# Layer norm of an eight-core transformer block: normalised halves on VectorE take the mean directly, and two halves change engines

**Profile.** How to read it: one execution, slowest core, us unless ns; L and a number is a source line. 1 busy time by engine, 2 the same in 40 slices (tenths; PEclk the granted TensorE clock), 3 DMA queues, 4 the chain that set the end, 5 groups by cost and what they waited for, 6 DMA issues and landing times.

```text
span 289.8 us, 6099 instructions; the slowest of 8 cores (281.4 to 289.8 us)
## 1 busy us (share of the span) xinstructions
PE 263.2 (91%) x2085; PEld 172.0 (59%) x2085; DVE 216.5 (75%) x546; ACT 167.3 (58%) x262; POOL 169.8 (59%) x211
## 2 busy tenths in 40 slices
PE   8689669899999998999999999999999998978992
PEld 3257446675645454646666657566447666447892
DVE  6315332599988979978989876988994996586955
ACT  1034313441379837497667877627897767743870
POOL 4237703886365865653868557776884676746521
PEclk9799988999999999999999999999999999999998
DMA  5989976212501733511710351263153112000004
GB/s 115 137 68 222 87 58 159 61 42 84 147 3 37 208 76 113 161 45 40 201 28 20 98 158 42 60 184 114 35 148 93 46 43 75 3 1 2 0 3 144
DMA packets 19668, 24.35 MB, mean 84 GB/s; under 512 B 6853, under 2 KB 11030, under 8 KB 19638
## 3 DMA queue, kind: packets, MB, share of 16 engines
q1 hardware_dynamic: 17910, 19.64, 25.1%
q0 software_dynamic: 768, 2.75, 9.6%
q10 hardware_dynamic: 960, 1.57, 2.1%
HBM read 7.17 MB, written 2.20 MB: 32 GB/s over the span
## 4 chain that ended last, share of the span: by engine, by line
PE 49%; DMA 17%; DVE 14%; POOL 6%; issue 5%; ACT 4%; SPq 3%; ACTq 0%; POOLq 0%; DVEq 0%
DMA emb<-in_table,row_id 8%; PE ps_pv L465 7%; DMA inv_dram<-inv_sums 5%; PE ps_L L575 4%; PE ps_C L498 3%; DMA inv_rows<-inv_dram 3%; PE ps_L L520 3%; PE ps_A L498 3%; DVE ps_C L859 3%; PE ps_pv L594 3%; DVE ps_B L859 2%; PE ps_B L451 2%; PE ps_A L451 2%; DVE ps_A L859 2%; ACT probs L653 2%
## 5 line engine op out<-in xcount | busy, mean ns | idle before, releaser
L1010 POOL TENSOR_SCALAR_AFFINE_SELECT probs<-probs 128x512 f32<-128x512 f32 x64 | 41.3, 654 | 41.6 <-ACT probs L653 34.6
L465 PE MATMUL ps_pv<-probs,vx 128*17 128x128 f32 (+3 forms) x512 | 43.2, 437 | 0.5 <-POOL probs L1010 0.4
L653 ACT ACTIVATE probs<-ps_A 128x1024 f32<-128x1024 f32 (+2 forms) x34 | 30.1, 884 | 8.1 <-PE ps_A L451 7.9
L859 DVE CUSTOM_DVE_ANT_0 ps_C<-ps_C,cst 128x512 f32<-128x512 f32 (+1 forms) x52 | 31.5, 645 | 4.0 <-PE ps_C L434 3.9
L653 ACT ACTIVATE probs<-ps_B 128x1024 f32<-128x1024 f32 (+2 forms) x33 | 29.3, 887 | 7.3 <-PE ps_B L451 6.5
L653 ACT ACTIVATE probs<-ps_C 128x1024 f32<-128x1024 f32 (+2 forms) x29 | 25.3, 871 | 10.6 <-PE ps_C L451 7.2
L859 DVE CUSTOM_DVE_ANT_0 ps_B<-ps_B,cst 128x512 f32<-128x512 f32 (+1 forms) x44 | 27.5, 664 | 1.8 <-PE ps_B L434 1.3
L1018 POOL DMA_INDIRECT emb<-in_table,row_id x16 | 16.3, 1017 | 18.0 <-PE ps_B L486 8.2
L859 DVE CUSTOM_DVE_ANT_0 ps_A<-ps_A,cst 128x384 f32<-128x384 f32 (+1 forms) x32 | 18.9, 632 | 2.4 <-PE ps_A L434 2.3
L840 DVE BATCH_NORM_STATS2 ln_stats<-h 128x6 f32<-128x256 f32 x28 | 10.4, 411 | 13.5 <-ACT h L680 13.5
L465 PEld LDWEIGHTS ps_pv<-probs,vx 128*17 128x17 f32 x512 | 10.1, 96 | 17.4 <-issue 8.3
(11 more groups left out here) (356 smaller groups left out, 704.0 us busy)
## 6 DMA issues: line engine op xcount, KB each, us to landing
qs<-qk_hi SPq DMA_DIRECT2D x28, 128.0 KB, 2.5
ks<-qk_hi SPq DMA_DIRECT2D x28, 128.0 KB, 2.6
ks<-qk_lo SPq DMA_DIRECT2D x14, 128.0 KB, 2.4
qs<-qk_lo SPq DMA_DIRECT2D x14, 128.0 KB, 2.5
y<-y_raw SPq DMA_DIRECT2D x48, 32.0 KB
inv_rows<-inv_dram SPq DMA_DIRECT2D x12, 128.0 KB
out_h<-gate SPq DMA_DIRECT2D x6, 256.0 KB, 2.3
probs<-in_w_qkv SPq DMA_DIRECT2D x1, 768.0 KB
```

The lines of the kernel that those rows point to most:

```text
L465: mm = pe.matmul(ps_pv[32 * hd:32 * hd + D + 1, P * sbk:T], vx[par][:, sbk, HG * g + hd, :], probs[sbk][:, hd % 2, hd // 2, :], start=(sbk ...
L653: act.activation(to, src, ACT.Exp, scale=SCALE).then_inc(emptied[SLOT[item, key]], 1)
L859: dve.tensor_tensor_reduce(out=src, in0=src, in1=mask[:, T - width:T], scale=1.0, scalar=LOWEST, op0=ALU.add, op1=ALU.max, accum_out=rowma ...
L1010: pool.affine_select(out=diag, in_=diag, compare_op=ALU.is_ge, fill=0.0, base=0, pattern=[[0, HG], [1, P]], channel_multiplier=-1).then_in ...
```

**Starting point.**

| what | value |
|---|---|
| median of 3 runs | 290.25 us (288.27 to 290.54) |
| span of the profiled execution, core 5 | 289.8 us |
| spans of the eight cores | 281.4 to 289.8 us |
| mean granted clock of TensorE, median of the dies | 0.990 and 0.993 of full speed |
| TensorE, matmuls | 263.2 us busy, 91% of the span |
| VectorE | 216.5 us, 75% |
| ScalarE | 167.3 us, 58% |
| GpSimd | 169.8 us, 59% |

**Task.**

```python
h = embedding(x)                     # three tables, each with its projection to 256 channels
n = layernorm(h)                     # (h - mean) / sqrt(var + 1e-5), over the channels
q, k = rope(n @ wq.T + bq), rope(n @ wk.T + bk)           # 16 heads of 16
y = softmax(causal(q @ k.T / 4)) @ (n @ wv.T + bv)
h = h + y @ wp.T + bp
n = layernorm(h)
p = previous_token(n)
r = sigmoid((mu_r * n + (1 - mu_r) * p) @ W_r.T)
k = relu((mu_k * n + (1 - mu_k) * p) @ W_k.T) ** 2
out = h + r * (k @ W_v.T)
```

**Patch.** Where VectorE normalises, it computes (x - mean)*rstd from the mean itself and waits for the reciprocal standard deviation only; GpSimd leaves out the two shift instructions of such a half. A half that ScalarE normalises keeps its shifts, and the waits on them are counted anew. Two halves go from ScalarE's list to VectorE's: `n11.0`, which is put between `s11.0` and `x0.0`, and `n20.3`, which is put between `s20.3` and `p1.3`. The seven other halves of the ScalarE list and the seven of VectorE's stay where they are.

In the lists (the rest of them is as it was):

```diff
     "act": (
-        ... E0.1 n11.0 E1.1 E2.1 x1.0 v0.0 ...
+        ... E0.1 E1.1 E2.1 x1.0 v0.0 ...
-        ... rh1.2 n20.3 z0.3 kh0.2 r0.2 z1.3 ...
+        ... rh1.2 z0.3 kh0.2 r0.2 z1.3 ...
     "dve": (
-        ... s10.0 n10.0 wqkv.0 s11.0 x0.0 x1.0 ...
+        ... s10.0 n10.0 wqkv.0 s11.0 n11.0 x0.0 x1.0 ...
-        ... p0.3 s20.3 p1.3 s21.3 n21.3 mix0.3 mm0.3 ...
+        ... p0.3 s20.3 n20.3 p1.3 s21.3 n21.3 mix0.3 mm0.3 ...
```

In the code:

```diff
+def centred_first(item, key):
+    return ("n" + item[1:], key) in ORDER["dve"]
+
+def shifts(item, key):
+    scaled = [unit for unit in ORDER["pool"] if len(unit[0]) == 3 and unit[0][:2] == "p" + item[1] and not centred_first(*unit)]
+    return 2 * scaled.index(("p" + item[1:], key)) + 2
...
-            engine.wait_ge(ln_shift[j], TB * b + 2 * u + 2)
+            if centred_first(item, b):
+                engine.wait_ge(ln_rstd[j], 2 * b + u + 1)
+            else:
+                engine.wait_ge(ln_shift[j], shifts(item, b))
...
-                    step = engine.tensor_scalar(to[:, tb, :], x[:, tb, :], rstd, shift, ALU.mult, ALU.add)
+                    step = engine.tensor_scalar(to[:, tb, :], x[:, tb, :], ln[j]["mv"][:, tb, 0:1], rstd, ALU.subtract, ALU.mult)
...
                 pool.tensor_tensor(rstd, ln[j]["var"][:, half], minus_half[:, half], ALU.pow).then_inc(ln_rstd[j], 1)
+                if centred_first(item, b):
+                    return
```

**Effect.** New time over old: 1.006, so slower.

| what | before | after |
|---|---|---|
| median of 20 runs | 290.47 us (287.53 to 302.29) | 291.52 us (289.88 to 294.68) |
| ratio after to before, 95% interval | | 1.006 (1.0036 to 1.0085) |
| profiled execution: its own time, and span of the slowest core | no own time; 289.8 us (core 5) | 289.88 us; 288.1 us (core 0) |
| spans of the eight cores | 281.4 to 289.8 us | 284.1 to 288.1 us |
| VectorE busy | 216.5 us | 217.9 us |

The changed kernel is slower by 0.6%, that is 1.7 us of 290.5, with an interval of 1.0 to 2.5 us. The ratio goes by the fast runs alone, as some executions of either kernel are in a slower state; the two medians, over all 20 runs each, lie 1.05 us apart, a ratio of 1.0036. The two profiled spans point the other way, 288.1 against 289.8 us, and say nothing on that: they are one execution each, and the cores of one execution lie up to 8.4 us apart.

What follows compares the result with a forecast made beforehand. It took the head as bound by the embedding gather, the middle by TensorE's attention, and the tail as deciding, through VectorE's list and then TensorE: 290.25 + 1.4 - 0.2 = 291.4 us, range 288.8 to 293.6.

Steps and rivals of the forecast that it cites:

- likeliest class: Whole kernel: time within 1% of before, chance 0.79; faster by over 1% had 0.07, slower by over 1% 0.14.
- The delay of the second half: Tail: n20.3's wait ahead of p1.3 makes n21.3 start 1.4 us later, at 268.3 instead of 266.91.
- The first term: Tail: p1.3 starts 2.0 us later on VectorE, at about 265.4 instead of 263.37.
- moves by as much: Tail: the difference step behind n21.3 on VectorE moves by the same 1.4 us, from 267.74 to about 269.2.
- The path to the end: Tail: TensorE's last gate matmul, at 271.27, hangs on the difference step, so the end moves by 1.4 us.
- lost gain: Tail: the earlier transpose n20.3 might give is lost, behind a matmul needing the bank ps_L that p1.3 empties; no size.
- The head: Start of the kernel: moving n11.0 costs zero, as it and the later low part fall under the embedding gather.
- The middle: Between head and tail: the shifts that fall away give 0 to -0.3 us, TensorE being busy with attention.
- The way to the other side: Nine VectorE halves each save 0.6 us, 5.4 us less the 1.4 us: 286.2 us; faster by over 1% had 0.07.

**Why the prediction was right, and where its sizes were off.**

The main cause of the slower time is the place of one item: on VectorE the normalisation of the last sequence's first half (`n20.3`) stands ahead of the addition that starts the second half and holds it up by 1.87 us, 1.14 us of them idle, waiting for GpSimd's reciprocal, and most of the rest its own work. TensorE waits 1.26 us for that addition to empty the bank (ps_L) that its next matmuls write, and its transposes of the first half, ScalarE's copy of them and the matmuls behind come 1.0 us later, and the end with them. With that half alone put back on ScalarE the difference step, at which the two halves meet, starts at 6.03 us after the first addition (`p0.3`) instead of 7.09, in every core's trace. The eight cores' mean span then falls by 1.15 us and the time by 0.45%, with intervals that overlap. With the half kept on VectorE but put behind the second statistics the step starts at 5.52 us. So it is the place in the list, and not the work, that costs.

- **The time and the direction.** Forecast were 291.4 us and half a per cent more, measured 291.52 us and 0.6% (0.36 to 0.85%). The range and the likeliest class held. That the two times lie 0.1 us apart is in part luck: the tail was worth 1.0 to 1.2 us and not 1.4, the 0.2 us of gain in the middle didn't show, and what makes up for both is not explained.
- **The delay of the second half.** The prediction had the second addition 2.0 us late, the second statistics and the second reciprocal as late, and 0.6 us given back by the missing shifts, 1.4 us in sum. Measured were 1.87 us, 1.82 us at the second reciprocal, and 1.22 us at the second normalisation. The mechanism is as it said. The first term was 0.15 us too large: it put the addition behind the normalisation's full 0.73 us and a gap, where it started 0.65 us after the normalisation did.
- **The step that failed is "moves by as much".** The difference step moved by 1.04 us and not by 1.22 or 1.4. Before the change it stood behind ScalarE's copy of the transposed first half, which ended at 267.71 us, 0.03 us ahead of it, while VectorE was free about 0.2 us earlier. With the second half back on ScalarE and without shifts the second normalisation starts 0.6 us earlier, at 4.60 us, and the step still starts at 6.03 us, after 0.69 us of waiting for that copy. A delay of the normalisation counts only beyond that slack.
- **The path to the end was another one.** The prediction let TensorE's gate matmul hang on the difference step. It moved by 1.02 us, and VectorE's last instruction by 1.0 us (1.16 us in the mean of the cores), but the operand that it starts with was ready about 1.25 us ahead of it, before and after. It stood behind matmuls of sequence 2, and these waited for GpSimd, which waited for an item that stands behind the same copy in ScalarE's list. The copy came 1.02 us later because the transposes did. The wait for the bank, which the prediction took for a lost gain only, is thus what carried the cost. No run moved an item of this path alone, so that it binds is read from the rows and not shown by an edit.
- **The lost gain.** That the transposes of the first half come no earlier held; they came 1.06 us later. TensorE's list has them behind the matmuls that wait for the bank.
- **The head.** The prediction had the first moved half (`n11.0`) cost nothing, under the gather of embedding rows. The low part behind it came 1.0 us later. Putting that half back changed neither the tail nor, by more than their spread over the cores, the start of the attention matmuls. With it put back, the time was 0.33% above that of the kernel with only the second half back, which is what the tail gives. The kernel with only the second half back took 0.01% more than the one with no half moved in one comparison and 0.29% more in another, both inside the intervals. So no cost of it is shown.
- **The middle.** It had put 0 to -0.3 us on the shifts that fall away, and with the mean taken directly and nothing moved the ratios were 0.9973 and 1.0004. So the saving can't be told from none. The way to the other side was 5.4 us from nine halves. For the seven halves of that kernel it would be 4.2 us, 1.4%, and the lowest bound of its two intervals is 0.62% below the kernel before.
- **What stays open.** The tail is worth 1.0 to 1.2 us, 0.35 to 0.4%. Three comparisons gave 0.6, 0.7 and 0.78% for the changed kernel. The lowest bounds, 0.31 to 0.36%, allow the tail alone, but all three middle values lie above it. So 0.2 to 0.4% more may be there, and no trace shows where; the spread of the first attention matmul over the cores, 6.7 us in one execution, would hide it.

How the shifts price out is told by the move of the second half made without the direct mean: there the second half's normalisation is at 7.66 us instead of 6.44, 1.22 us for two pairs of shifts. One shift instruction writes one element per partition and took 265 ns in the kernel before.

On VectorE the new form costs nothing. It reads the mean and the reciprocal as two operands of one element per partition, and its median was 410 ns where scale and shift took 408 ns, for a tile of 128 x 256 (401 and 412 ns where the result goes to the tile `gate`). The two rows show instructions and min/median/max in ns, before and after:

```profile
L632 DVE TENSOR_SCALAR xn<-h,ln_rstd,ln_shift x6: 403/408/1359, 23.0 to 96.7; 128x256 f32<-128x256 f32 x6
```

```profile
L644 DVE TENSOR_SCALAR xn<-h,ln_mv,ln_rstd x8: 404/410/1358, 22.3 to 95.7; 128x256 f32<-128x256 f32 x8
```

**What to carry to other kernels.**

Before an item that waits is put into an engine's in-order list, look at what stands behind it and could already run: what stands behind pays for that wait and for the item's work, and on the engine that the item came from its time was free, as that engine was idle there. If the work fits better on the new engine, put it behind the next item whose time covers the wait; here the same half behind the second statistics started with no idle time, and the dependent step came 0.5 us earlier than before instead of 1.0 us later. And count a delay or a gain at the step that joins the paths: a slack of about 0.2 us there took part of the delay, and 0.6 us of saved shifts bought nothing. Then follow the last matmuls back through what TensorE really stands behind, bank by bank and list by list, as the nearest data dependence need not be the one that binds.

**What the runs showed of the hardware.**

- With the shifts left in, TensorE's idle time ahead of one group of matmuls was 1.87 to 1.93 us, and within some 1 to 6 us the granted clock fell to about a half, the 1.2 GHz level, on five of the eight cores. The end came at 29.01 to 29.15 us after `p0.3` on four of them, at 28.14 on the one where the clock was back at 1.00 well before the gate matmul, and at 27.73 to 27.74 on the three where it stayed at 1.00 up to the last matmuls. With 1.25 to 1.30 us at the same place, in the changed kernel, it stayed at 0.99 or more from 250 to 285 us on all eight cores in three profiled executions. A wait and a fall of the clock behind it went together here, and the fall cost up to 1.4 us; that the longer wait is its cause isn't shown, as three cores with the same wait kept the clock.
- The cores of one execution with the same instructions start their first attention matmul up to 6.7 us apart (55.61 to 62.34 us), while the stretch from the last sequence's first addition to its gate matmul agrees between cores to 0.02 us. A change of 1 us is read from the tail's rows at once; from the time of the slowest core, 20 runs of either kernel left an interval 1.5 us wide.
